# Nine shared places for fields and row sources, and 34 output stages

**Trace summary.** How to read it: one execution, slowest core, us unless ns; L and a number is a source line. 1 busy time by engine, 2 the same in 40 slices (tenths; PEclk the granted TensorE clock), 3 DMA queues, 4 the chain that set the end, 5 groups by cost and what they waited for, 6 DMA issues and landing times.

```text
span 180.5 us, 3193 instructions; the slowest of 8 cores (174.9 to 180.5 us)
## 1 busy us (share of the span) xinstructions
PE 162.3 (90%) x688; PEld 129.5 (72%) x688; DVE 127.2 (70%) x162; ACT 129.3 (72%) x210; POOL 98.8 (55%) x154
## 2 busy tenths in 40 slices
PE   5359996969999999999998976999999999999892
PEld 4048884837888888888786854688888888888681
DVE  1142455995989979988799635798787974676762
ACT  0542474659977779989996552999899693959563
POOL 0111311896995947767759290789687773230410
PEclk9999999999999999999999999999999999999999
DMA  3899999969999999999999999999999997482956
GB/s 92 94 389 244 317 311 360 365 158 372 236 340 246 351 230 360 251 389 316 339 349 291 330 324 392 292 348 307 291 336 304 333 378 294 161 349 115 362 217 251
DMA packets 16003, 53.20 MB, mean 295 GB/s; under 512 B 1904, under 2 KB 2160, under 8 KB 14576
## 3 DMA queue, kind: packets, MB, share of 16 engines
q1 hardware_dynamic: 15984, 52.99, 91.4%
HBM read 21.53 MB, written 31.46 MB: 294 GB/s over the span
## 4 chain that ended last, share of the span: by engine, by line
PE 57%; DMA 23%; SPq 6%; issue 4%; DVE 3%; ACT 3%; POOL 3%; DVEq 0%; ACTq 0%; POOLq 0%
PE parts L593 31%; PE sums L569 21%; DMA raw<-wt 12%; DMA seconds<-xt 11%; PE parts L569 3%; SPq L438 2%; DVE staged L984 2%; SPq L453 2%; PE parts L585 2%; SPq L480 1%; POOL w_plain L858 1%; ACT staged L851 1%; POOL s_raw L870 1%; PE sums L585 1%; DVE t_split L940 1%
## 5 line engine op out<-in xcount | busy, mean ns | idle before, releaser
L569 PE MATMUL sums<-x_split,w_plain 128*128 128x512 f32 x264 | 66.1, 390 | 2.7 <-DVE staged L984 2.1
L569 PEld LDWEIGHTS sums<-x_split,w_plain 128*128 128x128 f32 x264 | 49.3, 188 | 14.1 <-issue 3.9
L593 PE MATMUL parts<-t_split,w_strassen 128*128 128x512 f32 x180 | 48.5, 391 | 0.3 <-DVE t_split L940 0.2
L858 POOL TENSOR_TENSOR w_plain<-raw,w_plain 128x256 fp32r<-128x256 f32 x30 | 23.2, 774 | 42.4 <-ACT w_plain L710 42.4
L773 ACT ACTIVATE staged<-staged,biases 128x1024 f32<-128x1024 f32 x28 | 32.2, 1151 | 19.6 <-DVE staged L984 18.2
L988 DVE TENSOR_TENSOR staged<-parts,seconds 128x512 f32<-128x512 f32 x60 | 39.9, 685 | 1.7
L984 DVE TENSOR_TENSOR staged<-sums,seconds 128x1024 f32<-128x1024 f32 x22 | 26.9, 1220 | 18.9 <-PE sums L569 14.1
L593 PEld LDWEIGHTS parts<-t_split,w_strassen 128*128 128x128 f32 x180 | 33.4, 188 | 8.7 <-issue 1.9
L593 PE MATMUL parts<-x_split,w_strassen 128*128 128x512 f32 x135 | 36.1, 392 | 3.2 <-POOL w_strassen L892 2.2
L593 PEld LDWEIGHTS parts<-x_split,w_strassen 128*128 128x128 f32 x135 | 24.9, 188 | 10.0 <-issue 5.1
L892 POOL TENSOR_TENSOR w_strassen<-raw,w_strassen 128x384 fp32r<-128x384 f32 x15 | 17.6, 1173 | 6.5 <-ACT w_strassen L729 6.5
(11 more groups left out here) (39 smaller groups left out, 160.8 us busy)
## 6 DMA issues: line engine op xcount, KB each, us to landing
out<-staged SPq DMA_DIRECT2D x58, 512.0 KB, 15.0
seconds<-xt SPq DMA_DIRECT2D x9, 1024.0 KB, 19.1
raw<-wt SPq DMA_DIRECT2D x30, 256.0 KB, 14.3
firsts<-pt SPq DMA_DIRECT2D x2, 1024.0 KB, 11.5
seconds<-pt SPq DMA_DIRECT2D x4, 256.0 KB, 8.3
seconds<-xt SPq DMA_DIRECT2D x2, 512.0 KB, 10.1
out<-staged SPq DMA_DIRECT2D x3, 256.0 KB, 2.6
out<-staged SPq DMA_DIRECT2D x2, 128.0 KB, 2.1
```

What stands on the lines that cost most here:

```text
L569: mm = pe.matmul(bank, w_plain[:, w, m, PLAIN_BLOCK[m][c]], x_split[:, turn.row % 2, x, c, tile(t)], start=(c == 0 and w == HI and x == HI ...
L593: mm = pe.matmul(parts[:, bank], w_strassen[:, w, weights], samples(x), start=(opens and w == HI and x == HI), stop=(closes and w == LO), ...
L858: nc.gpsimd.tensor_tensor(w_plain[:, LO, half.m], raw_of(half.unit)[:, half.m::2], w_plain[:, HI, half.m].bitcast(F32), ALU.subtract).then ...
```

**Old kernel.**

| what | value |
|---|---|
| median of 3 runs | 182.32 us (180.96 to 183.63) |
| the profiled execution: time, span of its slowest core (core 2) | 182.05 us, 180.5 us |
| spans of cores 0 to 7 | 180.4, 175.4, 180.5, 174.9, 180.1, 175.0, 178.9, 176.0 us |
| busy: PE, DVE, ACT, POOL | 90%, 70%, 72%, 55% |
| TensorE clock granted, core 2 | 1.000 |
| DMA queue, share of 16 engines; bytes | 91.4%; 53.2 MB, of them 31.46 MB written |
| chain that ended last | PE 57%, DMA 23% (weights 12%, fields 11%), SyncE's queue 6% |
| a weight load in that chain, from 92.23 us | 21.57 us to landing |
| SyncE's waits ahead of the third row's source (L459, L462) | 7.1 and 4.3 us; request at 36.28 us |
| median from request to landing: field of 1 MB, weight of 256 KB, store of 512 KB | 19.1, 14.3, 15.0 us |

**Task.**

```python
# r_emb_inputs (2048, 16, 256), weight (120, 256, 256), bias (120, 256)
row_idx, col_idx = np.triu_indices(16, k=1)
p = emb_inputs[:, row_idx]
q = emb_inputs[:, col_idx]
out = jnp.einsum('bpe,pef->bpf', p, weight) * q + bias
```

**Patch.** The row sources and the second fields (12 places of 8 KB a partition) now share nine places. Slot 6 takes the place of row 1's source, slot 8 that of row 2's, slot 9 that of slot 4 and slot 10 that of slot 5, and each of these loads waits for the last reader of its place. Row 2's source has its own place and is requested in turn 2 without a wait, where it was requested in turn 1 behind row 1's last readers. The room goes to stages, 34 in place of 22. Slots 6, 7, 8, 9 and 10 are requested in turns 6, 7, 8, 8 and 9; the function taken out gave turns 7, 8, 9, 10 and 10.

```diff
-STAGES = 22
+STAGES = 34
...
-FIRST_PLACES = 1
+PLACES = 9
+PLACE_OF = (0, 1, 2, 3, 4, 5, 7, 6, 8, 4, 5)
+OWN_PLACE = {1: 7, 2: 8}
...
-LEAD_SECOND, LEAD_FIRST = 3, 7
-EARLY_SECONDS = 4
-def all_loads():
...
-FIRST_LOADS, LOADS = all_loads()
+LAST_OF_4 = [half for t in TURNS for half in t.halves if half.unit.j == 4][-1]
+ONLY_OF_5 = [u for u in STRASSEN if u.j == 5][-1]
+FIRST_LOADS = [0, 1, 2, 3]
+ROW_LOADS = {2: [2]}
+SLOT_LOADS = {4: [5], 6: [6], 7: [7], 8: [8, 9], 9: [10]}
+LOADS = {t.n: (ROW_LOADS.get(t.n, []), SLOT_LOADS.get(t.n, [])) for t in TURNS}
...
-        firsts = sbuf("firsts", [P, FIRST_PLACES, CHUNKS, COLS], F32)
-        seconds = sbuf("seconds", [P, SLOTS, CHUNKS, COLS], F32)
+        places = sbuf("places", [P, PLACES, CHUNKS, COLS], F32)
...
+        def second(f):
+            return places[:, PLACE_OF[f]]
...
             if row in OWN_FIRSTS:
-                return firsts[:, OWN_FIRSTS.index(row) % FIRST_PLACES]
-            return seconds[:, FIRST_SLOTS[row]]
+                return places[:, OWN_PLACE[row]]
+            return second(FIRST_SLOTS[row])
...
+            def wait_row_split(row):
+                sp.wait_ge(x_lo_ready, TILES * (row + 1))
+                for k in range(4):
+                    sp.wait_ge(t_summed[k], TROWS.index(row) + 1)
+
             def load_second(f):
-                sp.dma_start(seconds[:, f], x_cols[:, f]).then_inc(landed[f], 16)
+                if f == 6:
+                    wait_row_split(1)
+                if f == 8:
+                    wait_row_split(2)
+                if f == 9:
+                    sp.wait_ge(multiplied, LAST_OF_4.count + 1)
+                if f == 10:
+                    sp.wait_ge(s_multiplied, 4 * (ONLY_OF_5.n + 1))
+                sp.dma_start(second(f), x_cols[:, f]).then_inc(landed[f], 16)
 
             def load_first(row):
-                if row in OWN_FIRSTS[FIRST_PLACES:]:
-                    before = OWN_FIRSTS[OWN_FIRSTS.index(row) - FIRST_PLACES]
-                    sp.wait_ge(x_lo_ready, TILES * (before + 1))
-                    if before in TROWS:
-                        for k in range(4):
-                            sp.wait_ge(t_summed[k], TROWS.index(before) + 1)
                 sp.dma_start(first(row), p_cols[:, row]).then_inc(row_landed[row], 16)
```

More of the change, by code:

```diff
@@ L218 @@
 TROWS = sorted(LAST_STRASSEN)
-LEAD_SECOND, LEAD_FIRST = 3, 7
-EARLY_SECONDS = 4
-def all_loads():
[L229 to L246, removed]
-FIRST_LOADS, LOADS = all_loads()
+LAST_OF_4 = [half for t in TURNS for half in t.halves if half.unit.j == 4][-1]
+ONLY_OF_5 = [u for u in STRASSEN if u.j == 5][-1]
+assert not [u for u in PLAIN if u.j == 5] and not [u for u in STRASSEN if u.j == 4]
+FIRST_LOADS = [0, 1, 2, 3]
+ROW_LOADS = {2: [2]}
+SLOT_LOADS = {4: [5], 6: [6], 7: [7], 8: [8, 9], 9: [10]}
+LOADS = {t.n: (ROW_LOADS.get(t.n, []), SLOT_LOADS.get(t.n, [])) for t in TURNS}
 def rounds_next(turn):
@@ L488, in _ @@
             f = FIRST_LOADS[0]
-            sp.dma_start(seconds[:, f, 0], x_cols[:, f, 0]).then_inc(second_landed, 16)
+            sp.dma_start(second(f)[:, 0], x_cols[:, f, 0]).then_inc(second_landed, 16)
             load_weights(1)
-            sp.dma_start(seconds[:, f, 1], x_cols[:, f, 1]).then_inc(landed[f], 16)
+            sp.dma_start(second(f)[:, 1], x_cols[:, f, 1]).then_inc(landed[f], 16)
             sp.dma_start(biases[:], bt).then_inc(bias_landed, 16)
@@ L983, in multiply @@
                     done = parts[:, TILES * half.banks:TILES * (half.banks + 1)].rearrange("p t b -> p (t b)")
-                nc.vector.tensor_tensor(two_stages(half.h), done, seconds[:, u.j, m], ALU.mult
+                nc.vector.tensor_tensor(two_stages(half.h), done, second(u.j)[:, m], ALU.mult
                                         ).then_inc(multiplied, 1)
             def multiply_part(s, bank, m, t, h):
-                nc.vector.tensor_tensor(one_stage(h), parts[:, bank], seconds[:, s.j, m, tile(t)],
+                nc.vector.tensor_tensor(one_stage(h), parts[:, bank], second(s.j)[:, m, tile(t)],
                                         ALU.mult).then_inc(s_multiplied, 1)
@@ L1054, in multiply_last @@
                     nc.vector.tensor_tensor(two_stages(half.h)[:, piece], last_bank(k),
-                                            seconds[:, half.unit.j, half.m, piece], ALU.mult
+                                            second(half.unit.j)[:, half.m, piece], ALU.mult
                                             ).then_inc(last_multiplied, 1)
```

**Effect.** The edit cost 1.1% of the run time.

The kernel with the change takes 185.16 us (median of 22 runs, 182.06 to 199.02), the kernel before 182.39 us on the same chips (22 runs). The ratio is 1.011 (95% interval 1.008 to 1.014), about 2.0 us slower. The prediction was 179.6 us. The profiled execution took 183.54 us; its slowest core is core 1 with 182.0 us, and core 2, whose rows of before were shown, has 181.3 us.

The account below looks back on a forecast made before the run. The prediction took TensorE to bound the kernel, with 3.7 us of stops between 86 and 117 us within reach. Terms of 1.79 + 0.97, about 2.8 us, gave 179.6 us, range 177.2 to 182.4.

Parts of the forecast that it names:

- the third row's load no longer blocks SyncE near 30 us: Near 30 us: stores and weights behind this load start earlier, where the DMA engines had some idle time; no separate size given.
- the sum: Gain forecast for 86 to 117 us: 1.79 + 0.97, about 2.8 us, against bounds of 0 and 3.7.
- 1.79 us of TensorE's stops: 86 to 117 us: TensorE's stop behind VectorE's multiplication should go, with VectorE's waits of 4.71 us (slot 9) and 1.77 (store).
- the forecast was about 98: Slot 9, requested in turn 8, lands by about 98 us even at 21.6 us a load; it is needed at 105.6.
- Half of the weights' stops: 86 to 117 us: the weight queue comes a turn earlier, so half of 0.76 and 1.18 us goes, 0.97 us.
- the strongest against it: Turn 8's bunched loads and earlier stores delay weights past 21.6 us; three Strassen turns each stop TensorE some 2 us more: 187 us.

**Why the prediction was wrong.**

**The main cause.** The change is slower because the source of the third row (row 2 in the code), a load of 1 MB, now lands too late. Its request no longer waits, and so stands behind two more stores and a weight in a DMA queue that stays full. ScalarE comes to the cast of it before it has landed. It was requested at 32.2 us in place of 36.3 and landed at 48.0 us in place of 43.3 (core 2). ScalarE stood for 3.9 us, TensorE behind it, near 50 us, for 3.15 us (mean of eight cores, where the kernel before has no stop), and on six cores the granted clock then fell. With that request alone moved in the kernel before, the ratio was 1.017 (1.003 to 1.031, three runs), with the same stop on all cores. With the request moved to turn 0 in the changed kernel, at 17.1 us, the stop was gone and the ratio 0.999 (0.992 to 1.006) in place of 1.011 (1.008 to 1.014).

**A second cost, behind the first.** The earlier requests of the second fields cost time of their own. With the third row's request put back behind its wait in the changed kernel, the stop near 50 us was gone, but the ratio was 1.013 (1.000 to 1.027, two runs): TensorE stood for late weights instead, 2.77 us as a mean, most of it near 97 us. With 22 stages besides, so that only the shared places and the earlier slots are left of the change, the ratio was 1.009 (1.004 to 1.015) and these stops were 3.60 us. The sharing itself shows no price: in the trace of the changed kernel SyncE's new waits for the shared places held it up on no core. So restoring the wait alone would not have made the change a gain, and the two costs do not add up: the change with both measured 1.011. Why the request in turn 0 came out better than the one behind its wait is not shown; their intervals overlap.

**The step that failed.** The prediction said: the third row's load no longer blocks SyncE near 30 us, so stores and weights behind it start earlier, where the DMA engines had some idle time. All of that happened. It was counted in favour of the change, and the sum has no term for what it could cost. What was not asked is who needs the load, and when, and what stands ahead of it after the change. TensorE uses the third row only in turn 8, but ScalarE casts it at the end of turn 4, at 44 us, ahead of a copy that TensorE needs at once. In the kernel before, the load landed in 7.0 us in a stretch where the DMA engines had time to spare (share 0.60 in 36 to 40 us); with stores and a weight ahead of it (share 1.04) it took 15.8. The wait that the change took away had worked as a priority. Its removal cost 3.15 us of stops and, counted with the lower clock behind them, 4.6 us, where the prediction had nothing.

**What held, and why it was worth nothing.** The prediction counted 1.79 us of TensorE's stops, behind VectorE's waits for the field in slot 9 and for stores, as gone. These waits did go: slot 9 landed at 96.7 us on core 2, where the forecast was about 98, and VectorE waited for neither. The stops of 60 to 125 us fell from 2.37 to 0.89 us as a mean of the cores, and from 3.96 to 2.30 us on core 2, for which 2.8 us less was forecast. But most of it was lent by the stop near 50 us, in which the queue caught up: behind it, in 64 to 68 us, the DMA share of core 2 was 0.76, against 1.04 before. With only the third row's request moved in the kernel before, these late stops fell to 0.40 us with the slots and stages untouched. Where the stop near 50 us was taken away, stops of 2.8 us stood between 84 and 109 us.

**Half of the weights' stops counted as gone.** The prediction took half of two stops for Strassen weights on core 2, 0.76 and 1.18 us, as gone, a gain of 0.97 us. This term was mis-sized: they grew to 0.90 and 1.40 us. The prediction itself named this direction as the strongest against it. Slots 8 and 9 are requested together in turn 8, in front of weights that TensorE needs sooner. With the third row requested in turn 0 and the slots in the turns of before, the stops for weights near 97 us were gone from all eight cores, TensorE's stops were 1.40 us in place of 2.81, and the ratio was 0.988 (0.981 to 0.995). So a gain was to be had by the order of the requests: the third row earlier, the slots not.

**The clock was not in the sum.** In the kernel before, the longest stop after 44 us was 1.96 us, and the eight cores lost 0.43 us to a lower clock as a mean, all of it on two cores, behind stops of 1.93 and 1.96 us. After the change they lost 1.49 us, all of it at the stop near 50 us, and one core lost 3.4 us (granted clock 0.92, 0.50 and 0.73 in three stretches of 4 us that began with the stop). The level of 0.50 is 1.2 GHz, that of 1.00 is 2.4 GHz. By the Trainium skill, page "TensorE: Matmul & The Clock Gate", section "Part 1: The HAM clock gate", a gate between these two levels is set by how busy the array has lately been. These rows agree on six cores, with a drop to 0.50 that began late in the stop or up to 1.5 us behind it. The other two had stops of 2.87 and 3.16 us and no drop. No run took the clock apart from the stop, so its share is read from the trace alone.

**What stays open.** The worth of the twelve stages: with the third row's request behind its wait, 34 and 22 stages gave 1.013 (1.000 to 1.027) and 1.009 (1.004 to 1.015), which do not part. VectorE's waits for stores came back with 22 stages, 6.1 us on one core, so the stages do what they were meant to; whether that reaches the end is not settled. The kernel that came out at 0.988 kept the nine places and 34 stages, so what they gave to it is open too. The range of 177.2 to 182.4 us left no room for a loss, since the sum was bounded by 0 below.

**What to carry to other kernels.**

When a wait is taken out of the engine that issues the transfers, list what now gets ahead in the queue, and for each transfer the moment at which any engine first comes to it in its program, which may be long before the bottleneck uses the data (here turn 4 against turn 8). Where the DMA engines are busy throughout, judge a change of the loads by the whole order: a stop that vanishes in one place may have been the time in which the queue caught up for the next. Test the parts of a change alone and together, since two costs may hide each other. Move forward the load that nothing waits behind, and leave those that would stand in front of small urgent ones.

**What the runs showed of the hardware.**

A transfer's time to landing followed from the queue ahead of it: the same 1 MB took 7.0 us when one store was still under way, 15.8 us behind a full queue, and 18.7 us when it was requested at 17.1 us. In the changed kernel two stores, a weight, a store and this load, requested one after the other from 24 to 32 us, landed in that order (at 42.7, 43.7, 44.0, 46.3 and 48.0 us on core 2). All 111 transfers that SyncE requests on a core landed in the order of their requests, on all eight cores, in every kernel traced here. The Trainium skill, page "DMA: Bandwidth & Descriptors", section "Queues, rings and completion order", says that each DMA engine takes descriptors in the order of its ring but that completion is not in order of issue. The landings here came in order.
